# Target one-hots of the weighted sweeps made on ScalarE, and VectorE's order of work in a block changed

**Trace summary.** One profiled execution on the slowest core, in us unless ns is written; L12 is line 12 of the kernel. 1 busy time (PEld: TensorE's weight loads), 2 busy tenths in 40 slices (PEclk: granted clock), 3 DMA queues, 4 the chain that ended last, 5 costly groups with the idle time before them and its releaser, 6 DMA issues. The chain is left out here.

```text
span 14808.2 us, 303219 instructions
## 1 busy us (share of the span) xinstructions
PE 12584.4 (85%) x89467; PEld 9316.0 (63%) x89467; DVE 12265.3 (83%) x24377; ACT 5833.6 (39%) x12984; POOL 9308.0 (63%) x9516
## 2 busy tenths in 40 slices
PE   7999899999967777777777799799788888888888
PEld 4556555556557777777777677677555555555555
DVE  7888888888877777777777579579788888888887
ACT  2222222222234444444444576476433333333333
POOL 6777777777757777777777100100277777777775
PEclk6555655565655555555555699799777777777777
DMA  1111111111111111111111365365211111111111
GB/s 42 27 27 28 27 27 27 27 27 27 27 22 20 20 20 20 20 20 20 20 20 20 111 229 196 123 238 199 67 18 18 18 18 18 18 18 18 18 18 18
DMA packets 1127468, 699.79 MB, mean 47 GB/s; under 512 B 853602, under 2 KB 1063245, under 8 KB 1126862
## 3 DMA queue, kind: packets, MB, share of 16 engines
q1 hardware_dynamic: 823208, 542.05, 13.0%
q0 software_dynamic: 304160, 156.34, 7.4%
HBM read 681.29 MB, written 16.07 MB: 47 GB/s over the span
## 5 line engine op out<-in xcount | busy, mean ns | idle before, releaser
L587 POOL DMA_INDIRECT weighted_rows<-in_x,weighted_idx x3140 | 3143.0, 1001 | 1032.9 <-issue 890.4
L587 POOL DMA_INDIRECT weighted_rows<-x_after_convolved,weighted_idx x3140 | 3098.0, 987 | 1102.6 <-issue 920.8
L934 POOL DMA_INDIRECT coupled_rows<-x_after_weighted,coupled_idx x3125 | 2956.3, 946 | 962.1 <-issue 950.0
L704 ACT ACTIVATE weighted_weights_ps<-weighted_seeds 128x1344 f32<-128x1344 f32 x1263 | 1628.6, 1292 | 3732.7 <-DVE weighted_to_s L803 3669.4
L945 PE MATMUL coupled_win<-coupled_onehot,coupled_prod 128*125 128x64 f32 x12500 | 2462.2, 388 | 697.3 <-DVE coupled_prod L1138 696.8
L615 PE MATMUL weighted_weights_ps<-weighted_w_out,weighted_hidden 64*128 64x256 f32 x10096 | 2365.8, 570 | 741.7 <-ACT weighted_weights_ps L704 730.8
L945 PEld LDWEIGHTS coupled_win<-coupled_onehot,coupled_prod 128*125 128x125 f32 x12500 | 2406.6, 302 | 737.3 <-DVE coupled_prod L1138 737.0
L626 PEld LDWEIGHTS weighted_weights_ps<-weighted_onehot,weighted_prod 128*128 128x128 f32 x12560 | 2124.0, 259 | 789.8 <-issue 770.0
L626 PE MATMUL weighted_weights_ps<-weighted_onehot,weighted_prod 128*128 128x64 f32 x12560 | 2325.7, 352 | 0.0
L615 PEld LDWEIGHTS weighted_weights_ps<-weighted_w_out,weighted_hidden 64*128 64x128 f32 x10096 | 1483.7, 270 | 1294.9 <-issue 1184.7
L795 DVE TENSOR_TENSOR weighted_v_v<-weighted_weights_ps,weighted_scaled 128x320 f32<-128x320 f32 x3768 | 1954.1, 573 | 0.0
(11 more groups left out here) (230 smaller groups left out, 15808.4 us busy)
## 6 DMA issues: line engine op xcount, KB each, us to landing
cells_src<-cell_sources SPq DMA_DIRECT2D x496, 800.0 KB
weighted_feat<-in_ef SPq DMA_DIRECT2D x635, 80.0 KB
weighted_rows<-in_x,weighted_idx POOLq DMA_INDIRECT x3140
weighted_rows<-x_after_convolved,weighted_idx POOLq DMA_INDIRECT x3140
coupled_rows<-x_after_weighted,coupled_idx POOLq DMA_INDIRECT x3125, 2.4
weighted_idx<-in_src_blocks SPq DMA_DIRECT2D x1264, 2.5 KB
weighted_sh<-in_sh SPq DMA_DIRECT2D x1264, 10.0 KB
coupled_sh<-in_sh SPq DMA_DIRECT2D x630, 22.5 KB
```

What stands on the lines that cost most here:

```text
L587: pool.indirect_dma_start(rows[s][:, t, :], None, table, bass.IndirectOffsetOnAxis(ap=idx[s][:, t:t + 1].bitcast(U32), axis=0))\
L704: nc.scalar.activation(banks[bank][:, 0:WIN_AT + WINDOW], seeds[:, :], ACT.Copy).then_inc(seeded, 1)
L934: pool.indirect_dma_start(rows[s][:, t, :], None, table, bass.IndirectOffsetOnAxis(ap=idx[s][:, t:t + 1].bitcast(U32), axis=0))\
```

**Starting point.**

- Timed runs, median (lowest to highest): 14796.43 us (14794.13 to 14814.06)
- Profiled execution, span: 14808.2 us
- TensorE busy: 12584.4 us (85%)
- VectorE busy: 12265.3 us (83%)
- GpSimd busy: 9308.0 us (63%)
- ScalarE busy: 5833.6 us (39%)

**Task.**

```python
# L0, the first weighted sweep (L3, the last, is alike: three layers with silu, 8 features in)
h = relu(edge_feat @ W1 + b1)
w = (h @ W2 + b2).reshape(e, 4, MUL, MUL)              # 256 weights for each of 400,000 edges
w_000, w_011, w_101, w_110 = w[:, 0], w[:, 1], w[:, 2], w[:, 3]
s_e, v_e = s[src], v[src]                              # rows gathered by source
m0 = ALPHA * (einsum('ei,eio->eo', s_e * sh0, w_000) + C110 * einsum('eim,em,eio->eo', v_e, sh1, w_110))
m1 = ALPHA * (einsum('ei,em,eio->eom', s_e, sh1, w_011) + einsum('eim,eio->eom', v_e * sh0, w_101))
out0 = segment_sum(m0, dst, num_segments=n)            # sums by target; dst is sorted
out1 = segment_sum(m1.reshape(e, MUL * 3), dst, num_segments=n)
...
x = layernorm(x + L0(x, ...));  x = layernorm(x + L1(x, ...));  x = layernorm(x + L2(x, ...));  x = layernorm(x + L3(x, ...))
```

**Patch.** ScalarE makes the one-hot in place of VectorE: for each of the five tiles it writes the absolute distance between the window's node numbers and the tile's targets, and then one pass over all five computes relu(1 - distance). It does so two blocks ahead (for the deep sweep, in pairs ahead of the two seeds). The window's numbers are stepped by ScalarE too. TensorE's scatter waits for the one-hot by a semaphore of its own. VectorE starts a block with the product of the weights in PSUM (`s_v`) and makes `vsh` and `scaled` after it; the fold of the vector part (`v_v` halves added) now stands behind the add into the accumulator and ahead of the product `to_s`, and the sum of `s_v` is issued without waiting for `to_s`.

```diff
--- before.py
+++ after.py
@@ -443,23 +443,27 @@
             dve.sem_inc(stepped, 1)
         else:
             dve.memset(k["acc"][0:parts[0], 0:parts[1], :], 0.0).then_inc(stepped, 1)
-        dve.tensor_copy(iota[:, :], k["iota0"][:, :]).then_inc(stepped, 1)
+        self.numbers = 1 if iota is not None else 0
+        if self.numbers:
+            dve.tensor_copy(iota[:, :], k["iota0"][:, :]).then_inc(stepped, 1)
         dve.memset(base_f[:, :], float(NODES)).then_inc(stepped, 1)
-        dve.wait_ge(stepped, 3)
+        dve.wait_ge(stepped, self.numbers + 2)
         dve.tensor_copy(base_f[:, lead:lead + blocks], k["lo"][:, 0:blocks]).then_inc(stepped, 1)
-        dve.wait_ge(stepped, 4)
+        dve.wait_ge(stepped, self.numbers + 3)
         dve.tensor_copy(base[:, :], base_f[:, :]).then_inc(stepped, 1)
-        dve.wait_ge(stepped, 5)
+        dve.wait_ge(stepped, self.numbers + 4)
 
     def next_window(self, p):
 
         dve = self.dve
-        dve.tensor_scalar(self.iota[:, :], self.iota[:, :], float(WINDOW), None, ALU.add).then_inc(self.stepped, 1)
+        if self.numbers:
+            dve.tensor_scalar(self.iota[:, :], self.iota[:, :], float(WINDOW), None, ALU.add).then_inc(self.stepped, 1)
         dve.tensor_scalar(self.base_f[:, :], self.base_f[:, :], float(WINDOW), float(NODES), ALU.add, ALU.min)\
            .then_inc(self.stepped, 1)
-        dve.wait_ge(self.stepped, p * 3 + 7)
+        per_pass = self.numbers + 2
+        dve.wait_ge(self.stepped, p * per_pass + (per_pass + self.numbers + 3))
         dve.tensor_copy(self.base[:, :], self.base_f[:, :]).then_inc(self.stepped, 1)
-        dve.wait_ge(self.stepped, p * 3 + 8)
+        dve.wait_ge(self.stepped, p * per_pass + (per_pass + self.numbers + 4))
 
     def bases(self, at, count=SLOTS):
 
@@ -497,7 +501,8 @@
         w_in, w_mid, w_out = sb("w_in", [fan_rows, P]), sb("w_mid", [P, P]), sb("w_out", [P, WPATHS])
         b_in, b_mid, b_out = sb("b_in", [P, 1]), sb("b_mid", [P, 1]), sb("b_out", [P, WPATHS])
         seeds = sb("seeds", [P, WIN_AT + WINDOW])
-        iota = sb("iota", [P, WINDOW])
+        iota, window_step = sb("iota", [P, WINDOW]), sb("window_step", [P, 1])
+        apart = sb("apart", [P, TILES, WINDOW])
         base_f, base = sb("base_f", [1, BEHIND + BLOCKS]), sb("base", [1, BEHIND + BLOCKS], I32)
         vsh = sb("vsh", [P, TILES, MUL, 3])
 
@@ -517,12 +522,14 @@
         stepped = sem("stepped")
         started, ended, held = sem("started"), sem("ended"), sem("held")
         armed, seeded = sem("armed"), sem("seeded")
+        distant, hot, numbered = sem("distant"), sem("hot"), sem("numbered")
         PARAMS = 16 * (11 if deep else 7)
         PER_BLOCK = 2 if deep else 1
         LAST_FEED = 1
         EARLY = 3
-        VEC = 5
-        ZEROED = SLOTS + 2
+        VEC = 4
+        HOT_AHEAD = 2
+        ZEROED = SLOTS + 3
         READY = ZEROED + 4
 
         with nc.Block() as block:
@@ -622,6 +629,7 @@
 
                 def scatter(b, slot, bank):
                     pe.wait_ge(msg_ready, b + 1)
+                    pe.wait_ge(hot, b + 1)
                     for t in range(TILES):
                         mm = pe.matmul(banks[bank][0:MSG, WIN_AT:WIN_AT + WINDOW], prod[slot][:, t, :],
                                        onehot[slot][:, t, :], start=False, stop=True, skip_group_check=True)
@@ -707,8 +715,49 @@
                     for u in range(PER_BLOCK):
                         layer(b, slot, u)
 
+                def one_hot(b, block, slot):
+
+                    rows = k["local"][:, bass.ds(block, 1), :].rearrange("p b t -> p (b t)")
+                    if not isinstance(b, int) or b > 0:
+                        act.wait_ge(hot, b)
+                    for t in range(TILES):
+                        step = nc.scalar.activation(apart[:, t, :], iota[:, :], ACT.Abs, bias=rows[:, t:t + 1], scale=-1.0)
+                    step.then_inc(distant, 1)
+                    act.wait_ge(distant, b + 1)
+                    nc.scalar.activation(onehot[slot][:, :, :], apart[:, :, :], ACT.Relu, bias=1.0, scale=-1.0)\
+                      .then_inc(hot, 1)
+
+                def next_numbers(p):
+                    nc.scalar.activation(iota[:, :], iota[:, :], ACT.Identity, bias=window_step[:, 0:1]).then_inc(numbered, 1)
+                    act.wait_ge(numbered, p + 2)
+
+                def turn(p, i, last):
+                    for s in range(SLOTS):
+                        n = (p * TURNS + i) * SLOTS + s
+                        following = lambda j: (0 * SLOTS if last else (i + 1) * SLOTS) + (s + j - SLOTS) \
+                            if s + j >= SLOTS else i * SLOTS + (s + j)
+                        if not deep:
+                            if last and s == SLOTS - HOT_AHEAD:
+                                next_numbers(p)
+                            one_hot(n + HOT_AHEAD, following(HOT_AHEAD), (s + HOT_AHEAD) % SLOTS)
+                            seed(n + BEHIND, (s + BEHIND) % 2)
+                            layers(n + SLOTS, s)
+                        elif s % PAIR == 1:
+                            for ahead in (4, 5):
+                                layer(n + ahead, (s + ahead) % SLOTS, 1)
+                                layer(n + ahead + 1, (s + ahead + 1) % SLOTS, 0)
+                            for ahead in (3, 4):
+                                if last and s + ahead - 1 == SLOTS:
+                                    next_numbers(p)
+                                one_hot(n + (ahead - 1), following(ahead - 1), (s + ahead - 1) % SLOTS)
+                                seed(n + ahead, (s + ahead) % 2)
+
                 turns = Turns(act, k)
+                nc.scalar.activation(iota[:, :], k["iota0"][:, :], ACT.Copy).then_inc(numbered, 1)
+                act.wait_ge(numbered, 1)
                 act.wait_ge(ones, READY)
+                for b in range(HOT_AHEAD + deep):
+                    one_hot(b, b, b)
                 act.wait_ge(armed, 1)
                 for b in range(2):
                     seed(b, b)
@@ -724,18 +773,10 @@
                         if b == BEHIND:
                             seed(b - 1, (b - 1) % 2)
                         layers(b, b)
-                with turns.flat() as g:
-                    for s in range(SLOTS):
-                        n = g * SLOTS + s
-                        if not deep:
-                            seed(n + BEHIND, (s + BEHIND) % 2)
-                            layers(n + SLOTS, s)
-                        elif s % PAIR == 1:
-                            for ahead in (4, 5):
-                                layer(n + ahead, (s + ahead) % SLOTS, 1)
-                                layer(n + ahead + 1, (s + ahead + 1) % SLOTS, 0)
-                            for ahead in (3, 4):
-                                seed(n + ahead, (s + ahead) % 2)
+                with act.Fori(0, turns.passes, 1) as p:
+                    with act.Fori(0, TURNS - 1, 1) as i:
+                        turn(p, i, False)
+                    turn(p, TURNS - 1, True)
 
             @block.vector
             def _(dve):
@@ -743,6 +784,7 @@
                     dve.memset(feat[s][:, :], 0.0).then_inc(ones, 1)
                 dve.memset(w_in[:, :], 0.0).then_inc(ones, 1)
                 dve.memset(w_mid[:, :], 0.0).then_inc(ones, 1)
+                dve.memset(window_step[:, :], float(WINDOW)).then_inc(ones, 1)
                 dve.wait_ge(params, PARAMS)
                 for of in (w_out, b_out):
                     dots = of[:, 0:2 * MUL * MUL].rearrange("h (o q i) -> h o q i", q=2, i=MUL)[:, :, 0, :]
@@ -751,7 +793,7 @@
                 dve.wait_ge(ones, ZEROED + 3)
                 dve.tensor_copy(seeds[:, 0:WIN_AT].rearrange("p (t n) -> p t n", t=TILES),
                                 b_out[:, None, :].broadcast_to([P, TILES, WPATHS])).then_inc(ones, 1)
-                win = Windows(dve, k, iota, base_f, base, stepped, (P, 1), BEHIND)
+                win = Windows(dve, k, None, base_f, base, stepped, (P, 1), BEHIND)
                 dve.sem_inc(summed, 1)
                 dve.sem_inc(w_used, 2)
 
@@ -771,14 +813,8 @@
                             x, h, scaled = rows[s], sh[s], scaled_pair[s % 2]
                             harm = h[:, :, 1:4][:, :, None, :].broadcast_to([P, TILES, MUL, 3])
                             vecs = x[:, :, MUL:].rearrange("p t (i m) -> p t i m", m=3)
-                            win.one_hot(onehot[s], i * SLOTS + s).then_inc(vec, 1)
                             dve.wait_ge(gathered[s], g * (16 * TILES) + 16 * TILES)
                             dve.wait_ge(loaded[s], g * 32 + 32)
-
-                            dve.tensor_tensor(vsh[:, :, :, :], vecs, harm, ALU.mult).then_inc(vec, 1)
-                            dve.tensor_tensor(scaled[:, :, MUL:], x[:, :, :],
-                                              h[:, :, 0:1].broadcast_to([P, TILES, FEAT]), ALU.mult)\
-                               .then_inc(rows_scaled, 1)
 
```

(16 more changed lines are left out.)

**Effect.** Run time went up by 0.93%.

The changed kernel took 14,915.85 us, median of four runs (14,896 to 14,969), against 14,798.99 before: ratio 1.0093, 95% interval 1.0068 to 1.0118. Measured again later, in one session with two other kernels, it took 14,813.8 against 14,810.3: ratio 0.9986, interval 0.9964 to 1.0008. So it is between no change and 1% slower; it is not faster.

What follows compares the result with a forecast made beforehand. GpSimd's gathers were taken as the bound: half of their 0.27 us excess and a little of the 0.1 us of waits made 0.13 us a block, 160 us in all, giving 14,640 us, range 14,430 to 14,860.

Steps and rivals of the forecast that it cites:

- What bounds the sweeps: Both sweeps: GpSimd, issuing five gathers a block with its own issue gaps, sets the rhythm of 6.53 us a block.
- the one-hot on VectorE slows the gathers: Both sweeps: slow gathers lie over the one-hot, an excess near 0.27 us a block; half of that was taken as gain.
- the one-hots' passes on ScalarE: ScalarE: five 64-wide passes and one of 320 add 2.2 us a block, using slack in 4.3 us of idle.
- the seed that comes later by the moved fold: The fold ahead of the accumulator product delays the next seed by 0.6 us, which uses slack.
- The rival that came true: Last sweep: one-hots before seeds, TensorE's clock low: VectorE's weights wait grows 0.3 us a block or more; 14,950 us; chance 0.20.

**Why the prediction was wrong.**

It said 14,640 us, and 14,916 was measured. Point by point:

1. **What bounds the sweeps: right.** GpSimd's five gathers and their issue gaps paced both before. In the first sweep a gather fell from 1002 to 966 ns, 0.18 us a block over 628 blocks, 113 us, and the sweep fell by 108. The forecast had 0.13 us a block.
2. **That the one-hot on VectorE slows the gathers: right for the order that VectorE had, and not in general.** Before, the 376 of 2295 gathers that began while a one-hot ran took 1236 ns, the others 957. Either edit removes it: with VectorE's old order and the one-hots on ScalarE the gathers took 967 ns and the first sweep 3992 us; with the new order and the one-hots still on VectorE they took 957 ns and the first sweep 3958, because the one-hot then no longer stands where a gather begins. The forecast did not see the second way. The new order by itself took 14,591 us, ratio 0.9857: about the gain that was forecast for the whole change.
3. **That the one-hots' passes on ScalarE, reckoned at 2.2 us a block, and the seed that comes later by the moved fold use slack: wrong for the passes, and this is the step that failed.** They were put at nothing because ScalarE was idle for 4.3 us a block, and a mean of idle time says nothing on order or on what follows. The passes took 1.7 us, less than reckoned, and still ScalarE's wait for VectorE ahead of the seeds fell from 637 to 107 us in 3000, and the last sweep went from 4078 to 4248 us. With the same order of VectorE, on one chip, the one-hots on ScalarE made the last sweep 221 us longer (4209 against 3988) and GpSimd's wait for TensorE there 0.48 us a block in place of 0.05. In the first sweep the same passes did go into slack: 3955 us with them, 3962 without. The later fold is innocent: with VectorE's old order restored under ScalarE's one-hots the last sweep took 4324 us, and with the new order alone 3987.
4. **The rival that came true, only in part as told.** It said that two one-hots ahead of two seeds make ScalarE's loop too long when TensorE is at its low clock, at 0.3 us a block or more in the last sweep, near 14,950 us. Its sign and its place were right, and that the loss falls in stretches at the low clock. The sweep lost 0.27 us a block; that the total came so near is in part luck, as the same kernel took 14,814 us when it was measured again. Its mechanism, one-hots ahead of the seeds, was not it: with the two seeds made ahead of the two one-hots ScalarE waited 377 us for VectorE there in place of 107, and the last sweep still took 4236 us.

**The main cause.** The change joins two edits that pull apart. VectorE's new order by itself gains 1.25 to 1.43% (14,614 and 14,591 us). The one-hots on ScalarE take that back: with the same order on the same chip the kernel took 14,614 us without them and 14,814 with them, and the last sweep 3988 and 4209. They lose it at GpSimd, which waits 0.48 us a block for TensorE's scatter in place of 0.05, while its gathers and gaps take the same 6.3 us. It waits while TensorE's granted clock stays at 1.2 GHz for long at a stretch: 1048 us of the sweep lie in low stretches of over 30 us, against 133, and in such a stretch TensorE, 95% busy, needs 8.2 us a block. Of GpSimd's 283 us of waiting for TensorE in the sweep 240 lie in those stretches; without ScalarE's one-hots it waits 46 us in all. The whole of the time at the low level did not grow alike: 1836 us against 1579.

**What stays open.** Why the stretches get long. Taking 0.40 us a block off VectorE made the last sweep 79 us longer, ScalarE's six passes, unused, 57 us, and both together 75 us on another chip. These come from one profiled execution each; the medians of the whole kernels differ by 26, 27 and 55 us, and with the new order and VectorE's one-hots the last sweep took 3987 us on one chip and 4040 on another, so neither part by itself is well measured. The other 147 us appear only in kernels where TensorE's scatter takes its one-hots from ScalarE; that the hand-over is their cause is argued by what is left, not shown. No wait of TensorE for a one-hot shows in the trace. How long the stretches are does not settle the price either: with the seeds put first 1812 us lay in stretches of over 30 us, and the last sweep took 4236 us. The 56 us between the sweeps are not explained either.

**What to carry to other kernels.**

Two edits that are each meant to free the same engine should be timed apart: here one gave 1.4% and the other took it away. Where a ring is paced by one engine at a fixed rate (GpSimd's gathers), look at whether the other engines can hold that rate in their worst stretch, here TensorE at 1.2 GHz, not on average; what is lost there is not made up later. Idle time of an engine, as a mean per block, does not show that work put on it is free. A slow instruction that lies over another asks for two experiments, the other taken away and the other moved in time: here each cured the gathers, and the second left ScalarE alone.

**What was not expected of the hardware.**

- Leaving out 0.40 us a block of VectorE's work (one-hots made once) did not make the kernel faster: 14,737 us against 14,711, with the last sweep at 4119 us against 4040 and TensorE's stretches of over 30 us at 1.2 GHz at 717 us in place of 444, in one profiled execution each.
- The order of VectorE's instructions alone changed the mean of GpSimd's gathers from 1002 to 957 ns, with a median that stayed at 947. A gather that began in the first 0.05 us of a one-hot of 0.48 us took 1270 ns, one that began 0.40 us into it 946.
- The changed kernel was 0.9% slower than before in one session and equal to it in another, beyond the intervals of either; between the two its last sweep differed by 39 us (4248 and 4209), its first by 34, and the unchanged code between by 26.
